# A decoder layer on one core: shared and routed experts in one block, routed rows combined ahead of the shared sum

**Trace summary.** One profiled execution on the slowest core, in us unless ns is written; L12 is line 12 of the kernel. 1 busy time (PEld: TensorE's weight loads), 2 busy tenths in 40 slices (PEclk: granted clock), 3 DMA queues, 4 the chain that ended last, 5 costly groups with the idle time before them and its releaser, 6 DMA issues. The chain is left out here.

```text
span 2115.6 us, 32916 instructions
## 1 busy us (share of the span) xinstructions
PE 1662.6 (79%) x9692; PEld 1077.1 (51%) x9693; DVE 1539.9 (73%) x2577; ACT 1064.5 (50%) x2396; POOL 1270.3 (60%) x948
## 2 busy tenths in 40 slices
PE   5777787777787787643688888887398999999695
PEld 4444444444444444322455655555386555555484
DVE  3699999999999999994459888887322444444288
ACT  3677777777777777741234443443111333333221
POOL 0889989889889988884646787743300333333100
PEclk9899999999899999856789999998699999999898
DMA  5444555455555454403874445331360222222422
GB/s 160 116 114 110 121 121 120 103 119 120 121 121 121 120 120 116 109 16 100 168 174 111 126 122 129 113 106 63 121 227 22 87 85 84 87 84 85 154 116 80
DMA packets 176570, 237.59 MB, mean 112 GB/s; under 512 B 23953, under 2 KB 111889, under 8 KB 174354
## 3 DMA queue, kind: packets, MB, share of 16 engines
q1 hardware_dynamic: 159122, 201.11, 36.5%
q0 software_dynamic: 9888, 27.80, 3.6%
q10 hardware_dynamic: 7424, 7.00, 1.3%
HBM read 171.49 MB, written 66.30 MB: 112 GB/s over the span
## 5 line engine op out<-in xcount | busy, mean ns | idle before, releaser
L270 POOL TENSOR_TENSOR inject<-dx_n,bc_n 128x2048 f32<-128x2048 f32 x128 | 579.0, 4534 | 142.8 <-DMA dx_n<-dup_rows 105.8
L403 ACT ACTIVATE ps_h<-delta_n,a_neg 128x256 f32<-128x256 f32 x1024 | 425.2, 462 | 128.8 <-DVE hc L539 93.9
L526 DVE TENSOR_TENSOR_SCAN ps_h<-ps_h,inject 128x1024 f32<-128x1024 f32 x160 | 365.7, 2286 | 23.8 <-ACT ps_h L403 23.8
L1119 ACT ACTIVATE expT<-ps_t 128x512 f32<-128x512 f32 x256 | 149.9, 596 | 263.4 <-PE ps_t L1508 261.4
L1214 DVE TENSOR_REDUCE neg_max<-ps_s 128x2 f32<-128x512 f32 x256 | 172.5, 679 | 97.5 <-PE ps_s L1497 97.3
L1971 POOL DMA_INDIRECT token_results<-e_y,e_y_row x110 | 107.4, 976 | 224.6 <-DVE e_y L2038 208.1
L526 DVE TENSOR_TENSOR_SCAN h_pool<-ps_h,inject 128x1024 f32<-128x1024 f32 x96 | 218.5, 2276 | 14.8 <-POOL inject L270 12.8
L279 POOL TENSOR_TENSOR h_pool<-h_pool,bc_n 128x1024 f32<-128x1024 f32 x96 | 226.0, 2355 | 0.0
L2067 PE MATMUL e_ps_h<-w,e_xT 128*128 x440 | 212.0, 604 | 5.9 <-issue 4.7
L539 DVE TENSOR_TENSOR hc<-ps_h,bc_n 128x1024 f32<-128x1024 f32 x160 | 195.6, 1223 | 5.9
L2024 DVE TENSOR_TENSOR e_hid<-e_ps_h,b 128x512 f32<-128x512 f32 x110 | 76.0, 691 | 146.1 <-PE e_ps_h L2067 146.1
(11 more groups left out here) (269 smaller groups left out, 3455.4 us busy)
## 6 DMA issues: line engine op xcount, KB each, us to landing
delta_n<-dup_rows SPq DMA_DIRECT2D x128, 256.0 KB, 4.4
dx_n<-dup_rows SPq DMA_DIRECT2D x128, 256.0 KB, 7.0
bc_n<-bc_rows SPq DMA_DIRECT2D x64, 256.0 KB, 4.5
xg<-slot_rows SPq DMA_DIRECT2D x110, 136.0 KB, 2.1
Ks<-k_rows SPq DMA_DIRECT2D x192, 64.0 KB
Qs<-q_rows SPq DMA_DIRECT2D x192, 64.0 KB
e_rows_in<-token_results SPq DMA_DIRECT2D x8, 1536.0 KB, 18.8
dup_rows<-delta SPq DMA_DIRECT2D x32, 256.0 KB, 5.7
```

Of the source, the lines that this page charges most:

```text
L270: nc.gpsimd.tensor_tensor(inject[:, at:at + 2, :, :], dx_n[c // 2][:, None, :, c % 2, :].to_broadcast([P, 2, JB, L]), bc_n[b % 2][:, 0, nq ...
L403: last = nc.scalar.activation(ps_h[k % 2][:, j, :], delta_n[c // 2][:, j, c % 2, :], ACT.Exp, scale=a_neg[:, c, nq, j:j + 1])
L526: nc.vector.tensor_tensor_scan(out.rearrange("p j t -> p (j t)"), ps_h[k % 2][:, :, :].rearrange("p j t -> p (j t)"), inject[:, k % RING, ...
L1119: nc.scalar.activation(expT[:, h % (2 * HG), :, :], ps_t[h % 2][:, :, :], ACT.Exp).then_inc(h_exp, 1)
```

**Starting point.**

| what | us |
|---|---|
| median of three runs | 2117.64 |
| profiled execution: its own time | 2117.46 |
| its span | 2115.6 |
| busy in the span: PE, DVE, POOL, ACT | 1662.6, 1539.9, 1270.3, 1064.5 |
| feed-forward part, first TensorE operation to the end of the span | 1518.38 to 2115.6 |
| TensorE's last down product of the first shared half | starts at 1615.95 |
| routed experts: first tile's transposes to the last down product's start | 1624.43 to 1975.84 |
| second shared half: a down product's start to the next one's | 2007.30 to 2019.05, so 11.75 |

**Computes.**

```python
scores = softmax(xt @ gate_w.T)                      # 15 experts
topk_w, topk_idx = top_k(scores, 3); topk_w /= topk_w.sum()
comb = zeros((T, E)).at[arange(T)[:, None], topk_idx].add(topk_w)
h = einsum('td,efd->etf', xt, fc1_w) + fc1_b         # routed experts, 256 wide
a = gelu(h[..., 256:]) * h[..., :256] * geglu_mult
y = einsum('etd,te->td', einsum('etf,edf->etd', a, fc2_w) + fc2_b, comb)
hs = xt @ s_fc1_w.T + s_fc1_b                        # shared expert, 512 wide
ys = (gelu(hs[..., 512:]) * hs[..., :512] * s_geglu_mult) @ s_fc2_w.T + s_fc2_b
x = layernorm(x + y + ys)
```

**Patch.** The three phases become one block, `feed_forward_phase`, with SBUF and PSUM buffers shared by the shared and the routed experts. TensorE transposes the next batch ahead of the linear up product; the first two tiles of the routed experts are turned ahead of the last down product of the first half, and the gate product of batch 8 is issued in the last step but one of the routed experts. The bias of the shared down product is added to `X` early, which leaves one VectorE operation after the product instead of two. Routed rows are loaded into the place of the first expert weights when the last results are out; they are added in an order given by a table, batches 14 and 15 before their shared sum, and batches 0 to 7 in the first rounds. LayerNorm's groups are 16, 12, 2 and 2 tiles; ScalarE applies scale and shift instead of VectorE.

```diff
 class SharedExpert:
+    def add_bias(self, v, n, b):
+        v.wait_ge(self.turned, n + 1)
+        self.nc.vector.tensor_tensor(self.rows(b), self.rows(b),
+                                     self.ffn.b_down[:, :].unsqueeze(1).to_broadcast([P, TT, D]),
+                                     ALU.add).then_inc(self.biased, 1)
...
-        nc.vector.tensor_tensor(self.y[:, :, :], self.ps_y[:, :, :],
-                                self.ffn.b_down[:, :].unsqueeze(1).to_broadcast([P, TT, D]),
-                                ALU.add).then_inc(self.y_made, 1)
-        v.wait_ge(self.y_made, b + 1)
-        nc.vector.tensor_tensor(at, self.y[:, :, :], at, ALU.add).then_inc(self.x_made, 1)
-        v.wait_ge(self.x_made, b + 1)
+        self.nc.vector.tensor_tensor(self.rows(b), self.ps_y[:, :, :], self.rows(b), ALU.add).then_inc(self.x_made, 1)
...
+def feed_forward_phase(nc, dram, X, ident, ffn, table, weights, lane, slots_dram, y_dram, out, begin):
...
+        rows = arena[:, 0:NT * TOPK * D].rearrange("p (t j d) -> p t j d", t=NT, j=TOPK)
+        y = [sb(f"e_y{j}", [P, 1, D]) for j in range(2)] + [s_act[:, 2 + j:3 + j, :] for j in range(2)]
+        ps_uh, ps_gx = ps("ps_uh", [P, FSC, L]), ps("ps_gx", [P, FSC, L])
+        ps_aa = [ps(f"ps_aa{j}", [P, DC, L]) for j in range(2)]
+        ps_yy = [ps(f"ps_yy{j}", [P, TT, D]) for j in range(2)]
+        ps_h = [ps_uh[:, 2 * j:2 * j + 2, :].rearrange("p c t -> p (c t)") for j in range(2)]
...
+        GROUPS = ((0, NT // 2), (NT // 2, NT - 2 * TT), (NT - 2 * TT, NT - TT), (NT - TT, NT))
...
         @block.sync
+            sp.wait_ge(e_yp, SLOT_TILES + 1)
+            sp.wait_ge(e_y, SLOT_TILES + 2)
+            for j in range(R):
+                sp.wait_ge(y_out[j], 16 * ((SLOT_TILES - j + R - 1) // R))
+            for r in range(half):
+                sp.dma_start(rows[:, r * PER:(r + 1) * PER, :, :], y_v[:, r * PER:(r + 1) * PER, :, :]
+                             ).then_inc(rows_got[r], 16)
...
         @block.scalar
+            def normalise(i):
+                a, z = GROUPS[i]
+                act.wait_ge(scale_made, i + 1)
+                for t in range(a, z):
+                    nc.scalar.activation(X[:, t, 0:D], X[:, t, 0:D], ACT.Identity, scale=r2[:, t:t + 1],
+                                         bias=shift[:, t:t + 1]).then_inc(normed, 1)
...
+            for i in range(1, len(GROUPS)):
+                take_root(i)
+                normalise(i)
...
         @block.vector
+            BEFORE = {1: (0,), 2: (2,), 3: (5,), 4: (8,), 5: (11,), 6: (13,), 7: (15,)}
+            AFTER = {1: (1,), 2: (3, 4), 3: (6, 7), 4: (9, 10), 5: (12,), 6: (14,)}
+            shared.add_bias(v, order(half), half)
+            for r in range(half):
+                b, n = half + r, order(half + r)
+                if r > 0:
+                    finish(b - 1)
+                for m in BEFORE.get(r, ()):
+                    combine(m)
+                if r == 0:
+                    for j in range(2, R):
+                        v.wait_ge(y_out[j], 16 * ((SLOT_TILES - j + R - 1) // R))
+                shared.gated_units(v, n)
+                if b + 1 < B:
+                    shared.add_bias(v, n + 1, b + 1)
+                for m in AFTER.get(r, ()):
+                    combine(m)
+                if r == 7:
+                    settle(14)
+                for m in (*BEFORE.get(r, ()), *AFTER.get(r, ())):
+                    if m < half or m in added:
+                        settle(m)
+                if r == 3:
+                    variance(0)
+                if r == 4:
+                    make_scale(0)
+                if r == 6:
+                    variance(1)
+            variance(2)
+            make_scale(1)
+            make_scale(2)
+            finish(B - 1)
+            settle(B - 1)
+            variance(3)
+            make_scale(3)
...
         @block.tensor
+            for b in HERE:
+                n = order(b)
+                shared.transposes(pe, n + 1, b + 1)
+                shared.up_linear(pe, n, b)
...
+                if b + 1 < half:
+                    shared.up_gate(pe, n + 1, b + 1)
+                else:
+                    pe.wait_ge(shared.gelu_made, n + 1)
+                    turn_x(0, 0, 0)
+                    turn_x(1, 0, 1)
+                shared.down(pe, n)
...
+                if t + 2 == SLOT_TILES:
+                    shared.up_gate(pe, order(half), half)
...
+            for b in range(half, B):
+                n = order(b)
+                if b + 1 < B:
+                    shared.transposes(pe, n + 1, b + 1)
+                shared.up_linear(pe, n, b)
+                if b + 1 < B:
+                    shared.up_gate(pe, n + 1, b + 1)
+                if b == half:
+                    pe.wait_ge(e_y, SLOT_TILES + 1)
+                shared.down(pe, n)
```

More of the change, by code:

```diff
@@ L48 @@
 XW = D + 16
+SKIPS = 3
 CTX = 5
@@ L1709, in gated_units @@
+    def gated_units(self, v, n):
+        v.wait_ge(self.gelu_made, n + 1)
+        v.wait_ge(self.up_done, n + 1)
+        if n >= 1:
+            v.wait_ge(self.down_done, n)
         for c in range(FSC):
-            last = nc.vector.scalar_tensor_tensor(self.act_T[:, c, :], self.ps_u[:, c, :],
-                                                  self.ffn.b_up[:, c:c + 1], self.gate[:, c, :],
-                                                  ALU.add, ALU.mult)
+            last = self.nc.vector.scalar_tensor_tensor(self.act_T[:, c, :], self.ps_u[:, c, :],
+                                                       self.ffn.b_up[:, c:c + 1], self.gate[:, c, :],
+                                                       ALU.add, ALU.mult)
@@ L1727, in transposes, with add_to_x @@
-    def transposes(self, pe, b):
+    def add_to_x(self, v, n, b):
+        v.wait_ge(self.down_done, n + 1)
+        v.wait_ge(self.biased, n + 1)
+        self.nc.vector.tensor_tensor(self.rows(b), self.ps_y[:, :, :], self.rows(b), ALU.add).then_inc(self.x_made, 1)
+    def transposes(self, pe, n, b):
+        if n >= 1:
+            pe.wait_ge(self.xT_made, n)
         for c in range(DC):
@@ L1737, in up, with up_gate, up_linear, down @@
                 last = self.nc.tensor.matmul(dst[:, c, :], self.ffn.up[:, k, at + c * P:at + (c + 1) * P],
-                                             self.xT[q][:, k, :], start=(k == 0), stop=(k == DC - 1))
+                                             self.xT[b % 2][:, k, :], start=(k == 0), stop=(k == DC - 1))
         last.then_inc(done, 1)
[L1741 to L1758, removed]
+    def up_gate(self, pe, n, b):
+        pe.wait_ge(self.xT_made, n + 1)
+        if n >= 1:
+            pe.wait_ge(self.gelu_made, n)
+        self.up(self.ps_g, b, FS, self.gate_done)
+    def up_linear(self, pe, n, b):
+        if n >= 1:
+            pe.wait_ge(self.acted, n)
+        self.up(self.ps_u, b, 0, self.up_done)
+    def down(self, pe, n):
+        pe.wait_ge(self.acted, n + 1)
+        if n >= 1:
+            pe.wait_ge(self.x_made, n)
         for s in range(TT):
@@ L1893, in sem @@
             return ctx.enter_context(nc.semaphore(name))
-        FC = FEC
-        R = 4
-        AHEAD = 2
+        half = B // 2
+        R, AHEAD = 4, 2
+        ROWS = 2 * R
+        W1, B1, B2 = NE * DC * 2 * FE, NE * 2 * FE, NE * D
+        arena = sb("arena", [P, W1 + B1 + B2])
+        w1 = arena[:, 0:W1].rearrange("p (e c f) -> p e c f", e=NE, c=DC)
+        b1 = arena[:, W1:W1 + B1].rearrange("p (e f) -> p e f", e=NE)
+        b2 = arena[:, W1 + B1:].rearrange("p (e f) -> p e f", e=NE)
@@ L1903, in expert_phase @@
[L1903 to L1910 removed]
+        xT = [s_xT[:, 1, j, :].rearrange("p (c t) -> p c t", c=DC) for j in range(2)]
@@ new lines, in feed_forward_phase @@
+        hid = [s_gate[:, 2 * j:2 * j + 2, :].rearrange("p c t -> p (c t)") for j in range(2)]
+        gate = [hid[j][:, FE:] for j in range(2)]
+        aT = [s_act[:, j, :].rearrange("p (c t) -> p c t", c=FEC) for j in range(2)]
+        expert_of = sb("expert_of", [1, SLOT_TILES], mybir.dt.int32)
+        tile_of = sb("tile_of", [1, SLOT_TILES], mybir.dt.int32)
+        filled = s_act[:, 0:2, :].rearrange("p c t -> p (c t)")[:, 0:NE * NT].rearrange("p (e t) -> p e t", e=NE)
+        iota_m = y[0][:, 0, 2 * NT * TOPK:2 * NT * TOPK + NT]
@@ L1911, in expert_phase @@
+        ps_lane = ps_aa[1][0:1, 0, :].rearrange("p (i t) -> p i t", i=2)
+        shared = SharedExpert(nc, X, ident, ffn, [s_xT[:, j, :, :] for j in range(2)], s_gate, s_act,
+                              ps_aa[0], ps_uh, ps_gx, ps_yy[0], SharedExpert.signals(nc, ctx))
+        w_in, rows_in, table_step, chain_s, lanes_turned = (
+            sem("c_" + n) for n in ("w_in", "rows_in", "table_step", "chain", "lanes"))
+        SHIFTED, TABLES_MADE, TABLES_TAKEN = 1, 2, 4
         x_in = [sem(f"e_x_in{j}") for j in range(R)]
@@ L1915, in expert_phase, with order, middle @@
             sem("e_" + n) for n in ("tr", "xT", "h", "hid", "gate", "act", "ta", "aT", "yp", "y"))
```

(201 more changed lines are left out.)

410 lines of the change are left out of this document (121 added, 289 removed).

**Outcome.** The edit saved 2.4% of the run time.

The kernel after takes 2068.84 us (median of 4 runs, 2065.08 to 2069.61) against 2117.97 us before: ratio 0.9764, 95% interval 0.975 to 0.9778, so 49.1 us less. The prediction was 2081 us with a range of 2072 to 2097 us: the direction was right, the gain larger than the range allowed. The profiled execution of after has a span of 2067.1 us.

What follows compares the result with a forecast made beforehand. The prediction took TensorE to set the feed-forward pace. First seam 9, hidden wait for x 2, second seam 20 and tail 6 summed to 37 us, so 2081 us; range 2072 to 2097 us.

Steps and rivals of the forecast that it cites:

- First seam: From first shared half to routed experts: 6.0 and 1.9 us of waits and 1 us slow start go, 9 us.
- wait for the gated units: Before the first half's last shared product: TensorE's wait of 1.85 us, taken off as 1.9 us.
- slow start: First expert product, 3.39 us after idle time at the first seam: 1 us taken off.
- Afterwards TensorE needs about 11.5 us a step: Feed-forward steps after the change: 11.5 us each for TensorE, against 11.75 us before.
- where 2 were forecast: Seven steps beside the first seam: transposing early hides the wait for the copied x, 2 us.
- VectorE's crowded rounds: Middle rounds with three combines, some 14 us against 11.5: 5 us of TensorE waiting, eating what removed waits give.
- The tail: Last shared product's start to last normalising operation's end, 20.8 us before: 6 us credited, last sum waiting behind ScalarE's twelve tiles.
- The other side: Routed experts: shared banks and a larger program cost 0.4 us per 110 tiles, 44 us, ending at 2125; slower 0.04.
- second seam: From routed experts to second shared half: gap of 15.8 us filled and gate product run warm, 20 us off.

**Why the prediction was wrong: the direction and the seams were right, the step was mis-sized.**

**The main cause of the gain** is that TensorE no longer stops between the three parts: the two seams gave 8.7 and 20.8 of the 48.7 us by which the feed-forward part became shorter. The pause between the routed experts and the second shared half, 21.0 us from the end of the last routed product to the linear product of batch 8, became 0.3 us. With only a block's end put back there the kernel took 2084.09 us instead of 2068.84, and TensorE resumed 11.98 us after the last scatter's start; with only a wait for the same results, in one block, it resumed after 2.50 us (2071.85 us). So some 9.5 us of the old pause were the end of the block, one in which GpSimd had scattered, and the rest was the scatter and landing of the last results, the transposes, and a gate product that ran 5.39 us after the idle time instead of 3.6. The forecast took 20 us for this seam; it gave 20.8, and 1.8 us of it came back among the routed experts.

**First seam.** The forecast was 9 us, from prefetched and turned tiles. Without the early load and turn, and with no block's end, the kernel took 2076.68 us, and 7.7 of the 8.65 us between the last shared product and the third routed up product came back. The composition was off: the 1.9 us wait for the gated units, which the forecast had removed, is still 1.37 us. The slow start, put at 1 us, was 1.5: in the kernel before 3.22 us passed from the start of the first routed up product to the next operation, where the merged kernel takes 1.72 us for each of its first two. Another 0.94 us came from turning the second tile early, which the forecast didn't price.

**The step that failed: "Afterwards TensorE needs about 11.5 us a step".** An undisturbed step takes 10.80 us. The forecast gives no working for 11.5, but it is what the durations of a step add up to: three groups of matmuls at 3.62 us and the transposes at 0.60 make 11.46. The groups start only 3.45 us after one another, though (1597.30, 1600.75, 1604.20 in the merged kernel), and the transposes take 0.44 us from start to start (1604.20, 1604.64), because the profile's modelled end of one group lies behind the start of the next. The Trainium skill's page "TensorE: Matmul & The Clock Gate", section "Step-by-step: what each phase is for", says that the draining of one matmul overlaps the filling of the next, so that in a stream they follow each other after the streaming time alone; the trace agrees, with 3.45 us from start to start and 3.62 us of duration. What the new order hides is thus 0.95 us a step, not 0.25: the wait for x, which ScalarE copies back once TensorE has turned it (0.69 us), and the restart behind it. With the transposes put back behind the linear product, and nothing else, the step was 11.75 us again, the first half 6.1 us longer, the second 2.9, and the kernel took 2079.55 us. In the first half the change of order was thus worth 6.1 us where 2 were forecast; for the steps of the second half the forecast had counted nothing, and they became 5.5 us shorter. Together that is 9.6 of the 12 us by which the forecast was off.

**VectorE's crowded rounds.** The forecast expected that three combines in one round would make TensorE wait 5 us, and that this would eat the waits that the change removes. The size was about right: against undisturbed steps of 10.80 us, the steps ending at 2017.66 and 2030.73 took 12.83 and 13.07 (not the 14 us that the forecast gave such a round), and the last product waited 1.81 us, so 6.1 us in all. The kernel before had lost 4.3 us to VectorE there (1.54 and 2.78). The two nearly cancel, as forecast; what was missing is the shorter step itself, seven times 0.95 us or 6.7 us as an estimate, of which 1.8 us went into the additional waiting.

**The tail**, from the start of the last shared product to the end of the last normalising operation, was forecast to be 6 us shorter and became 6.8 us shorter. Its mechanism was right too: VectorE idles 6.16 us while ScalarE normalises twelve tiles, and the last sum, at 2060.02, stands behind it although its product was done by about 2054.2. What the forecast left out is the last store: with two tiles left to store instead of four, the span ends 2.5 us after the last normalising operation instead of 5.3. With the LayerNorm put back to VectorE and to its old groups, the kernel took 2077.09 us: 7.9 us longer up to the last product, 0.9 less from there to the last normalising operation, 2.9 more behind it. The 2.9 us bear out the store; the 7.9 us hold for the place at which that kernel normalises sixteen tiles, ahead of gated units for which TensorE then waits 7.07 us. The kernel before had them behind such units, and its next wait was 1.54 us, so the gain from the move to ScalarE against the kernel before isn't shown.

**Combining ahead of the shared sum** for the last two batches was worth 2.5 us in the tail: with it undone the tail took 16.6 against 14.1 us. The whole time, 2068.45 us, doesn't show it.

**The other side.** The strongest way to a slower kernel was that each of the 110 routed tiles takes 0.4 us longer, which would have ended at 2125 us. It didn't happen: the stretch of the routed experts grew by 1.8 us in all, with a 3.62 us gate product placed in it.

The gap to the forecast, 12 us, is the sum of such terms: 3.8 more up to the third routed product, 5.5 in the second half's steps, 2.8 at the last store, 0.8 each at the second seam and in the tail, less 1.8 among the routed experts: 11.9. What stays open is what took the 9.5 us at the old block's end: the traces show all engines idle in it and nothing that names the cause, and no run changed the scatters alone.

**What to carry to other kernels.**

Price a stage that one engine sets by the distance between the starts of the same operation in two steps, not by the sum of durations; and look for the operation whose result another engine must copy back before the next can start, since moving it one operation earlier took 0.95 us off every undisturbed step here. Where blocks meet, look at what the one that ends did: where GpSimd had scattered until its end, the end cost 9.5 us beyond the landing; where GpSimd had long been idle, 0.4 to 0.5 us. When work stays on a shared engine, look at its place in the round: sixteen tiles normalised ahead of the units for which TensorE waits held it for 7.07 us; in the kernel before, which had them behind such units, the next wait was 1.54 us.

**What the runs showed of the hardware.**

**A block's end after GpSimd scatters.** Three ends of a block with scatters of GpSimd in it show a similar size: from the last scatter's start to the next block's first operation 12.3 us (before, routed to second half), 11.9 us (the merged kernel cut there, 1968.03 to 1979.97), and 10.8 us (before, attention to feed-forward, 1507.35 to 1518.18). The landing of a routed scatter is 2.4 us in the median. Two ends without scatters took 0.5 us (before, first shared half to routed) and 0.4 us (before, mixer to attention, 962.68 to 963.12). At both of these GpSimd had been idle for long, since 1508.3 and since 944.3 us, while at the dear ends it had just sent its last scatter. So the runs don't tell whether the scatters cost the time, or any work of GpSimd that ends shortly before the block does.

**The clock fell after a short wait in some runs, and the slow product cost nothing.** TensorE waits 1.87 or 1.88 us for VectorE ahead of the same down product, that of batch 12, in six of these kernels. In four of them (merged, block's end, wait for the results, routed rows behind the sums) the product then took 5.41 us, in two (no early load, old LayerNorm) 3.72 us. The windows of the merged kernel (busy us of each engine with its number of instructions, then the granted clock, DMA share and GB/s) show the first:

```profile
1966.00:2017.00 51.00, 49.79 (x239) 43.51 (x237) 40.86 (x115) 11.76 (x24) 1.62 (x2) 1.00 0.66 253
2017.00:2024.00 7.00, 6.34 (x24) 5.26 (x25) 7.00 (x19) 2.02 (x5) 0.00 (x0) 0.76 0.00 0
2024.00:2051.00 27.00, 24.88 (x116) 21.29 (x115) 25.48 (x77) 13.10 (x28) 0.00 (x0) 1.00 0.23 79
```

A granted clock of 0.76 over 7 us is a mixture of the two levels, 1.2 and 2.4 GHz; before it the engine had been busy for 49.79 of 51 us. The kernel without the early load shows the other case:

```profile
2024.60 3.72 PE L1740 MATMUL ps_yy<-s_down,s_act 128*128 128x256 f32 x16 [1.88 <-DVE s_act L1696]
...
2037.66 3.72 PE L1740 MATMUL ps_yy<-s_down,s_act 128*128 128x256 f32 x16 [2.00 <-DVE s_act L1696]
```

There the next product waits 2.00 us for VectorE, in the merged kernel only 0.31. The two steps up to it take 25.90 us in both kernels (2011.76 to 2037.66, and 2004.83 to 2030.73): VectorE set the pace, and the 1.7 us that the slow product took longer came off the next wait.
